# Weighted sums and feature splits reordered on VectorE, primed pieces of the next stage respread, first rows scaled from contiguous copies, one wide read ahead of stores

## The edit

Four things are changed.

1. First set of clips: ScalarE copies each of the ten phases of the samples into a contiguous buffer `xd` between its evictions of the quadratic stage, and writes the inverse root in the same order into `rd`; `scale_apart` multiplies these. The reciprocal and the root are done in two halves each.
2. MLP on VectorE: for i = 4, 8, 12 `weigh(i, 0)` is done just ahead of `weigh(i, 1)`, behind two `split_z`; `split_f(i + 2)` follows the last `split_z` of an iteration instead of the last `weigh`.
3. `PRIMED` spreads the same number of steps over iterations 11 to 14 instead of 12 to 14.
4. The fourth wide read of a step is issued ahead of the stores of rows at place 2 instead of behind them.

```diff
+FRONT = (("xd", [P, K0, CH], F32), ("rd", [P, CH], F32))
...
             rows(1)
-            wides(0, 3)
+            wides(0, 4)
             rows(2)
-            wides(3, 5)
+            wides(4, 5)
             rows(3)
...
+        def taken_apart(k):
+            nc.scalar.activation(xd[:, k].rearrange("p (r q) -> p r q", r=4), phases(k), ACT.Copy).then_inc(s.apart, 1)
+
+        def root_half(h):
+            act.wait_ge(s.inv_half, h + 1)
+            q = slice(h * CH // 8, (h + 1) * CH // 8)
+            ins = nc.scalar.activation(rd[:, :].rearrange("p (r q) -> p r q", r=4)[:, :, q],
+                                       var0[:, :].rearrange("p (q r) -> p r q", r=4)[:, :, q], ACT.Sqrt)
+            if h:
+                ins.then_inc(rstd_ready, 1)
+
+        act.wait_ge(x_in, 16)
         for j in range(NSTEP):
             turned_out(j)
-        roots(0)
+            if j:
+                taken_apart(j - 1)
+        for k in range(NSTEP - 1, K0):
+            taken_apart(k)
+        for h in range(2):
+            root_half(h)
         for m in range(NTAP):
             high(m)
...
-        pull(inverse(0), 2)
+        def inverse_half(h):
+            cols_of = slice(h * CH // 2, (h + 1) * CH // 2)
+            nc.vector.reciprocal(var0[:, cols_of], rstd0[:, cols_of]).then_inc(s.inv_half, 1)
+
+        def scale_apart(m):
+            if m == 0:
+                dve.wait_ge(rstd_ready, 1)
+            if m >= 3:
+                dve.wait_ge(low_ready, m - 2)
+            if m < K0:
+                dve.wait_ge(s.apart, m + 1)
+                nc.vector.tensor_tensor(ps[:, m % 3, :], xd[:, m], rd[:, :], ALU.mult).then_inc(scaled, 1)
+            else:
+                nc.vector.tensor_copy(ps[:, m % 3, :], rd[:, :]).then_inc(scaled, 1)
+
+        dve.wait_ge(var_ready, NSTEP)
+        chain(nc.vector.tensor_scalar(rstd0[:, :], var0[:, :], 1.0 / (P - 1), EPS, ALU.mult, ALU.add))
+        for h in range(2):
+            inverse_half(h)
         for m in range(NTAP + 1):
             if m < NTAP:
-                scale(m)
+                scale_apart(m)
             if m:
                 low(m - 1)
...
-PRIMED = {"tensor": {(12, 1): 2, (12, 4): 2, (13, 0): 2, (13, 1): 2, (13, 4): 2, (13, 7): 2, (14, 3): 2, (14, 6): 2},
-          "vector": {(12, 2): 2, (12, 5): 2, (12, 7): 2, (13, 1): 2, (13, 3): 2, (13, 5): 2, (13, 6): 2, (13, 7): 2,
+PRIMED = {"tensor": {(11, 1): 2, (11, 5): 2, (12, 3): 2, (12, 4): 2, (13, 0): 2, (13, 4): 2, (14, 1): 2, (14, 5): 2},
+          "vector": {(11, 3): 2, (11, 7): 2, (12, 1): 2, (12, 4): 2, (12, 7): 2, (13, 1): 2, (13, 3): 2, (13, 4): 2,
                      (14, 7): 2},
-          "scalar": {(13, 2): 2, (14, 0): 2, (14, 4): 2}}
+          "scalar": {(12, 5): 2, (13, 5): 2, (14, 3): 2}}
...
                 if layer == 1:
                     split_z(mlp_before(i) + j, i + 1, k)
+                elif (i and i % SUMS == 0) and k == 0:
+                    pass
                 else:
+                    if (i and i % SUMS == 0) and k == 1:
+                        weigh(i, 0)
                     weigh(i, k)
...
-                if j + 1 == len(mlp_order(i)) and i + 2 < NG:
+                if (layer, k) == (1, KC - 1) and i + 2 < NG:
                     split_f(i + 2)
```

More of the change, by code:

```diff
@@ L190, in buffers @@
     with ExitStack() as at:
-        skip(at, "gap3", FIRST_FREE * GS * T3 * 4)
+        lay(at, FRONT)
+        skip(at, "gap3", FIRST_FREE * GS * T3 * 4 - row_bytes(FRONT))
         lay(at, SETS)
@@ L308, in __init__ @@
         self.ones_set = sem("ones_set")
+        self.apart = sem("apart")
+        self.inv_half = sem("inv_half")
         self.ident_in = sem("ident_in")
@@ L407, in convolutions @@
     ps, S, wraw, wmean, w0, w0k, w0m, w0t, w0p = sb["ps"], sb["S"], sb["wraw"], sb["wmean"], sb["w0"], sb["w0k"], sb["w0m"], sb["w0t"], sb["w0p"]
-    part0, S0 = sb["part0"], sb["S0"]
+    part0, S0, xd, rd = sb["part0"], sb["S0"], sb["xd"], sb["rd"]
     x_in, c0_in, w_in, const_in, ones_set = s.x_in, s.c0_in, s.w_in, s.const_in, s.ones_set
@@ L629, in roots @@
         def roots(group):
-            act.wait_ge(inv_ready, group + 1)
+            act.wait_ge(inv_ready, group)
             nc.scalar.activation(rstd0[:, :], var0[:, :], ACT.Sqrt).then_inc(rstd_ready, 1)
+        def taken_apart(k):
[8 more added lines that the diff above has]
+        act.wait_ge(x_in, 16)
         for j in range(NSTEP):
             turned_out(j)
-        roots(0)
+            if j:
[4 more added lines that the diff above has]
+            root_half(h)
         for m in range(NTAP):
```

## What the kernel has to compute

```python
h = relu(cnorm(conv(x, conv0_w, conv0_b, 5, 3)))     # 1 -> 128 channels, T0 = 2048
h = relu(cnorm(conv(h, conv1_w, conv1_b, 4, 2)))     # T1 = 512
h = relu(cnorm(conv(h, conv2_w, conv2_b, 2, 1)))     # T2 = 256
h = relu(cnorm(conv(h, conv3_w, conv3_b, 2, 1)))     # T3 = 128
f = transpose(h)                                     # cnorm: over the 128 channels, ddof=1
z = gelu(f @ mlp_w1 + b1); z = gelu(z @ mlp_w2 + b2) # 128 -> 512 -> 512
imp = normalised(sigmoid(z @ mlp_w3 + b3))           # a weight for each time step
pooled = einsum('btn,btc->bnc', wmat(cumsum(imp)), f)# 128 steps -> 64
h = relu(cnorm(transpose(pooled)))
h = h + attention(layernorm(h)); h = h + experts(layernorm(h))
```

## The kernel as it stood

| | |
|---|---|
| time, median of 3 runs | 1086.37 us (1084.98 to 1088.91) |
| profiled execution | 1088.19 us, span 1086.4 us |
| granted clock, mean of the span | 0.978 |
| PE busy | 1014.5 us (93%) |
| DVE busy | 776.9 us (72%) |
| ACT busy | 608.8 us (56%) |
| POOL busy | 330.5 us (30%) |
| chain that ended last | PE 57%, DVE 20%, DMA 7%, issue 7%, ACT 6% |

### Profiler output for the unedited kernel

How to read it: one execution, slowest core, us unless ns; L and a number is a source line. 1 busy time by engine, 2 the same in 40 slices (tenths; PEclk the granted TensorE clock), 3 DMA queues, 4 the chain that set the end, 5 groups by cost and what they waited for, 6 DMA issues and landing times.

```text
span 1086.4 us, 15985 instructions
## 1 busy us (share of the span) xinstructions
PE 1014.5 (93%) x5004; PEld 793.4 (73%) x5004; DVE 776.9 (72%) x1717; ACT 608.8 (56%) x1147; POOL 330.5 (30%) x753
## 2 busy tenths in 40 slices
PE   6499999999999999999999998889999999799998
PEld 5378777777767877776777785666877677578887
DVE  6857777687786777777666778765556676799982
ACT  2345667566576566666656666643344333476765
POOL 1112344223343222333322230104002413387831
PEclk9699999999999999999999999999999999899998
DMA  2612245313425322435332321120000000122322
GB/s 68 171 31 70 74 124 152 80 41 99 111 87 151 98 51 70 128 111 144 95 84 53 87 79 50 50 94 18 1 1 1 1 2 1 55 60 70 85 74 55
DMA packets 62417, 77.98 MB, mean 72 GB/s; under 512 B 16201, under 2 KB 44716, under 8 KB 59836
## 3 DMA queue, kind: packets, MB, share of 16 engines
q1 hardware_dynamic: 57084, 60.10, 19.3%
q0 software_dynamic: 4960, 16.77, 6.2%
q10 hardware_dynamic: 288, 0.08, 0.0%
HBM read 54.51 MB, written 13.93 MB: 63 GB/s over the span
## 4 chain that ended last, share of the span: by engine, by line
PE 57%; DVE 20%; issue 7%; DMA 7%; ACT 6%; POOL 2%; SPq 1%; DVEq 0%; ACTq 0%; POOLq 0%
PE bank L1055 22%; PE bank L1472 15%; PE bank L1080 5%; DMA RB<-roots 5%; PE bank L1037 3%; DVE N L862 3%; DVE A L881 2%; PE bank L1105 2%; PE bank L1924 2%; DVE A L852 2%; DVE iv L960 2%; DVE ps L801 1%; PE bank L1016 1%; DVE st L1708 1%; DVE A L883 1%
## 5 line engine op out<-in xcount | busy, mean ns | idle before, releaser
L1055 PE MATMUL bank<-A,wc 128*128 128x512 f32 x1536 | 406.9, 399 | 1.9 <-DVE A L852 1.9
L1055 PEld LDWEIGHTS bank<-A,wc 128*128 128x128 f32 x1536 | 286.1, 189 | 79.1 <-issue 15.1
L852 DVE SCALAR_TENSOR_TENSOR A<-bank,A 128x512 fp32r<-128x512 f32 x256 | 170.9, 683 | 117.1 <-ACT A L643 115.2
L643 ACT ACTIVATE A<-bank 128x512 fp32r<-128x512 f32 x256 | 148.7, 598 | 92.5 <-PE bank L1037 89.5
L1472 PE MATMUL bank<-A,R 128*128 128x512 f32 x768 | 184.9, 395 | 5.8 <-ACT Y L1375 4.1
L1472 PEld LDWEIGHTS bank<-A,R 128*128 128x128 f32 x768 | 144.3, 189 | 44.3 <-ACT Y L1375 6.2
L1080 PE MATMUL bank<-A,wc 128*128 128x512 f32 x576 | 153.8, 402 | 14.9 <-DVE A L883 14.9
L1080 PEld LDWEIGHTS bank<-A,wc 128*128 128x128 f32 x576 | 106.0, 188 | 49.2 <-DVE A L883 25.7
L1037 PE MATMUL bank<-R,W 128*128 128x512 f32 x256 | 101.1, 399 | 20.8 <-DMA R<-scratch 20.8
L654 ACT ACTIVATE Y<-bank,bc 128x512 f32<-128x512 f32 x112 | 76.9, 686 | 71.9 <-PE bank L1055 49.5
L1375 ACT ACTIVATE Y<-bank,cols 128x512 f32<-128x512 f32 x64 | 43.9, 688 | 121.0 <-PE bank L1472 121.0
(11 more groups left out here) (162 smaller groups left out, 1323.0 us busy)
## 6 DMA issues: line engine op xcount, KB each, us to landing
RB<-roots SPq DMA_DIRECT2D x112, 256.0 KB, 4.1
scratch<-S SPq DMA_DIRECT2D x44, 256.0 KB, 2.5
R<-scratch POOLq DMA_DIRECT2D x62, 176.0 KB, 3.4
GW<-wx SPq DMA_DIRECT2D x64, 129.0 KB, 2.2
R<-scratch POOLq DMA_DIRECT2D x62, 88.0 KB, 3.7
xs<-in_xpad SPq DMA_DIRECT2D x4, 642.5 KB, 6.6
wx<-in_wr SPq DMA_DIRECT2D x1, 2064.0 KB
out<-O SPq DMA_DIRECT2D x16, 128.0 KB, 2.0
```

The lines of the kernel that those rows point to most:

```text
L643: nc.scalar.activation(A0[:, slot, 0, r, 1:T1 + 1], P0[r][:, :], ACT.Relu).then_inc(h0_high, 1)
L852: nc.vector.scalar_tensor_tensor(A0[:, slot, 1, r, 1:T1 + 1], P0[r][:, :], 0.0, A0[:, slot, 0, r, 1:T1 + 1].bitcast(F32), ALU.max, ALU.sub ...
L1055: mm = nc.tensor.matmul(conv_bank(g, s)[:, :], wc1[:, w, tap, :], A0[:, s % 2, x, r, o:o + T1], start=(n == 0), stop=(n == 23))
```

## Expected

VectorE's chain was taken to set the start ahead of the first convolution, TensorE to bound the MLP. Gains of 2.2 and 4.5 us sum to 6.7, from 1086.4 to 1079.7 us; range 1075.5 to 1084.5.

## On the chip

The edit hardly moved the run time (+0.3%).

| | before | after |
|---|---|---|
| time, median of 20 runs | 1088.06 us (1084.98 to 1090.41) | 1091.90 us (1087.65 to 1094.35) |
| ratio, 95% interval | | 1.003 [1.0019, 1.0041] |
| profiled execution, span | 1088.19 us, 1086.4 us | 1087.81 us, 1086.0 us |
| granted clock, mean of the span | 0.978 | 0.978 (20 runs: 0.970 to 0.981, mean 0.974) |

The kernel is slower by 0.3%, about 3.8 us; faster by 6.7 us was forecast (1079.7 us, from the 1086.4 of the first three runs). The profiled execution after is one of the quickest of its 20, so the two traces show the mechanism but less than its whole size: their spans differ by 0.4 us only.

What follows compares the result with a forecast made beforehand.

Steps and rivals of the forecast that it cites:

- "nothing" for the wide read: Wide read ahead of stores in three steps only; VectorE's late waits, 4.3 us, lie in other steps: no gain.
- First rows from contiguous copies: Ahead of the first convolution: ten row scalings each 0.26 us cheaper, ScalarE's copies free; 2.2 us counted in all.
- halving the reciprocal: Ahead of the first convolution: halving the 1.76 us reciprocal lets half a root hide, about 0.1 us.
- Sums and splits in the MLP: MLP: earlier splits remove most of TensorE's 5.4 us waits; moving the first sum perhaps 1 us more.
- Respread pieces: Last MLP iterations: some VectorE work leaves them, other work enters iteration 11; counted as nothing to 1 us.
- strongest way to a slower kernel: MLP iterations 11 to 13: earlier pieces hold TensorE while GpSimd slows VectorE, costing 8 us, 1088 us; slower: 0.07.

## Looking back

### Why the prediction was wrong

**The main cause.** The fourth wide read (of a step's inverse roots) ahead of three stores of rows makes the kernel slower; without it the other three parts gave neither a loss nor a gain that can be told from none. Alone it took the kernel before from 1087.79 to 1094.81 us (ratio 1.007 [1.004, 1.010]); put back in the changed kernel, it left 1088.22 (0.9997 [0.998, 1.0013]) instead of 1091.90, so that nothing of the loss remained. In every trace SyncE issued these DMAs in the order of the program. The three stores, which used to fill the time in which the queue had to wait for a free buffer, were pushed behind that wait, ahead of the fifth read. That read came later, the normalisation that needs it stands ahead of the split that TensorE waits for, and TensorE's wait for that split grew in the three groups of clips with such stores from 0.85, 1.23 and 1.43 to 1.48, 1.59 and 2.45 us, 2.0 us together. With the fifth read ahead of the stores too, the kernel took 1087.13 us against 1087.03, though the stores left later still: the place of the fifth read is the cause, and not that the stores leave late.

**The size** is told in part only. With the read alone moved, the waits grew by 2.4 us (3.51 to 5.93 in the three groups). The rest goes with the granted clock: it averaged 0.975 in those runs, 0.979 in the kernel before beside them. As an estimate from these means, 0.004 of some 1090 us is 4.4 us, and 2.4 and 4.4 are about the 7 measured. In the changed kernel the same line cost less, 3.7 us (1091.90 with it, 1088.22 without); the same working gives 2.2 us of waits and about 3 from clocks of 0.974 and 0.977, so the split is rough. In the traces the clock fell to its lower level (1.2 of 2.4 GHz) behind the wait of 2.45 us in the changed kernel (0.69 over 460 to 465 us) and behind one of 2.08 us with the read alone moved (0.66 over 305 to 310); in the kernel before it stayed at 1.00 behind the 1.43. But the length of one wait does not settle it: behind a wait of 2.56 us for the second layer's activation, which both kernels have near 720 us, it stayed at 1.00 in the kernel before and fell in the changed one (0.66 over 720 to 725). Only one execution of each was traced, so that the further loss of clock arises behind these three waits in the other runs is likely, not shown. The Trainium skill (TensorE: Matmul & The Clock Gate, What's actually happening) says that the number of matmuls which one kernel does at the lower clock after its start varies between runs. The traces agree: over 45 to 50 us the clock was 0.89 in the kernel before and 0.65 with both reads moved, though the two do the same work up to there. The mean clock of 20 runs of the changed kernel went from 0.970 to 0.981.

**The step that failed** is the prediction's "nothing" for the wide read, which cost 3.7 us in the changed kernel and 7 alone. It was read from VectorE's waits for these reads between 700 and 960 us, 4.3 us, where no such stores are, while the whole span had 16.3 us of them, 12.0 elsewhere. And it asked what the read that moves ahead gains, not what the one behind the displaced stores loses. This explains the loss, but not all of the 10.5 us between the forecast gain of 6.7 and the loss of 3.8: the terms for the first rows and for the respread pieces were too high as well, and a rest stays open.

**First rows from contiguous copies, 2.2 us forecast.** The mechanism was right: a row every 0.67 us instead of 0.92, ScalarE's copies off the chain. The first product came 1.6 us earlier in the trace, 1.3 of it by this part, as stores closer together took 3.15 us instead of 2.47 and the last of the eleven rows had to wait for the store that held its slot, one of six. The 0.1 us for halving the reciprocal did not come, as half a root took 0.43 us and the whole one 0.42. Alone, this part gave 0.9999 [0.998, 1.0019]: no gain that can be told from none.

**Sums and splits in the MLP, about 4 us forecast.** Right: with the pieces of the next stage left where they were, they gave 0.9952 [0.9937, 0.9968], 5 to 6 us (1081.25 against 1087.03), with no wait of TensorE for feature splits left, where there had been 5.4 us.

**Respread pieces, nothing to 1 us forecast.** Wrong in sign, as far as the runs tell: with them the MLP's part gave only 0.9977 [0.9957, 0.9996], about 2 to 2.5 us, so they took back about 3 us; the two intervals just overlap, and the traces show the same, 4.5 us. TensorE meets a new wait of 1.8 us for FT, the transposed features. Its wait for Xa, an input that VectorE scales for the next stage, is 2.9 us, of which 2.3 are there without the respread too; the rest goes with VectorE's pieces running beside GpSimd's pooling weights, where a subtraction takes 1.44 us instead of 0.69. About 1.7 us more, an estimate, went with the granted clock (0.67 instead of 1.00 over 885 to 890 us); one execution of each was traced. That the earlier pieces hold TensorE while GpSimd slows VectorE was the prediction's strongest way to a slower kernel, at 8 us; it came at about a third of that, and was not what turned the sign. The Trainium skill (GPSIMD Engine Reference, Specifications) says that GpSimd shares its SBUF interfaces with VectorE and contends with VectorE instructions that run in a 2-port performance mode or have two SBUF inputs; the trace agrees for this subtraction, which has two.

**What stays open.** With the wide read put back, the remaining parts gave 0.9997 [0.998, 1.0013], where the MLP's part alone gave 0.9977 [0.9957, 0.9996]; the intervals overlap, the traced execution of the former was fast (1082.09 us), and whether the first rows' part costs the MLP's gain through the clock (0.977 on average there, 0.979 with the MLP's part alone) was not tried.

### What to carry to other kernels

In a queue that issues in order, an entry that has to wait holds back everything behind it: before a DMA is moved ahead, see what fills the time of its wait now, and what stands right behind the entries that it displaces. Judge the order by the read that the critical engine waits for, which need not be the one moved. Pieces spread over a crowded stage are to be timed apart from the reordering that they come with, as here one won 5 us and the other gave 3 back.

### What the runs showed of the hardware

One microsecond more of waiting cost TensorE more than that microsecond in one trace: a wait grew from 1.43 to 2.45 us, the granted clock was 0.69 over the 5 us around its end, a product of 512 columns took 0.63 us instead of 0.39, and ten products lost 1.5 us. The same wait need not do so each time: behind 2.56 us the clock stayed at 1.00 in the kernel before and fell in the changed one (0.66). The mean clock differed between runs of one kernel by a hundredth (0.970 to 0.981), and its shift moved the median more than the profiled executions, 1086.4 and 1086.0 us in span, let one see. A conversion of 512 elements on VectorE took 0.42 us alone and 0.94 beside GpSimd, though it reads only one operand; a subtraction of two operands went from 0.69 to 1.44. A wide read behind three stores in the queue took 4.9 to 5.4 us to land in the three groups of the kernel before, and 4.2 to 4.4 with the same read ahead of the stores.
